# Another static order for TensorE in a gated cross-attention and mixture-of-experts kernel

## The chip, the core and the metric

The kernel runs on one core of a Trainium2 chip. The metric is the device time of one execution in microseconds (us); the median of three runs is given, and one further execution was profiled. Each engine (TensorE, VectorE, ScalarE, GpSimd, SyncE) works through its own list of instructions in order, and semaphores tie the lists together.

## The reference, cut to what matters

For 32 images with 100 queries of 128 channels and 1444 context rows of 64 channels, 16 heads of 8 channels:

```python
x = x + tanh(g_xattn) * xattn(layernorm(x), ctx_512, Wq, Wkv, Wo)
x = x + tanh(g_ffn) * ffn(layernorm(x), wqkv, w1, w2)
# xattn: softmax(Q K^T / sqrt(8)) V per head, then Wo
# ffn: 8 experts, top 2 by an attention-like router, silu(a) * g
```

Only the first line and the router of the second lie in the stretch that the change touches. The experts run after it.

## The kernel before, in words

The loop over the images `i` = 0 to 31 fills some 1190 us of the execution, from about 96 to 1284 us. Each image has `KT` = 12 steps `m`. In TensorE's list a step is: four score matmuls (L1384, a "score group") for the first half of the heads, then what stands at position **a** of the plan; four score matmuls for the second half, then position **b**; sixteen products with V (L1398) for the two score groups of the step before; then position **c**. ScalarE takes the exponential of each score group (L780), and a score group waits for the exponential two groups earlier, since two pairs of PSUM banks hold them.

The plan (`schedule`, printed below) says what stands at a, b and c. The kinds of work are:

- `s`: a **maximum**. The softmax needs each row's maximum before its scores are made for good, so 39 bf16 matmuls an image (`SM`, L1287) make a rough score of one block each, and VectorE reduces it (L927). They run one image ahead: at image `i` the list holds maxima 13 to 38 of image `i+1` and 0 to 12 of image `i+2` (`AHEAD`). `MAXES` says how many stand at each position of each step.
- `m`: the turn of the finished maxima (L1292), which waits for the 39th maximum; VectorE splits it in two rows (L944, L946), and SyncE copies these into the score operand of the next image.
- `k`, `v`: **K steps** and **V steps**, two of each an image. A K step (L1265, four matmul passes, image `i+2`) fills two banks, which ScalarE copies out (L697); ScalarE then rounds (L706), and GpSimd makes the lower parts (L606 to L611, 12 instructions an image). A V step (L1276, twelve passes, image `i+1`) fills two banks too, which ScalarE copies (L719, L722).
- `o`, `y`: the gathering of the finished image's output (L1300) and the product with Wo (L1306), with VectorE work behind each (L952, L956; L962, L907).
- `n`, `r`, `c`: turn, router product and counting for a group of four finished images.

All of these share three PSUM banks, 4 to 6, in turn (`lay_out`). A K or V step takes two. In TensorE's list each use waits until what held its bank before has been read out: a maximum waits for VectorE's reduction of the one three banks back, or for ScalarE's copy of a K or V step.

VectorE follows the same plan in the same order: at each step the reductions of positions a, b, c, and only then the layer-norm and routing steps that `STEPS` puts at this step (`l1` to `l11`, `r1` to `r30`). These come in groups of four images: with group `g` = images 4g to 4g+3, image 4g+4 has `l1` to `l6` at steps 4 to 9 and `l7` at step 11; image 4g+5 has `l8` to `l11` at steps 0 to 3, `n` and `r` at steps 5 and 7, and `r1` to `r4` at steps 8 to 11; image 4g+6 has `r5` to `r21` at steps 0 to 10, one or two a step, and `c` at 11; image 4g+7 has `r22` to `r30` at steps 1 to 9. `l11` is the long one: four instructions on line 1020 and one on 1023.

GpSimd's list for image `i` is: the block operand of image `i+2` (L595, once the maxima of image `i` have all been made, which is at step 7 of image `i-1`), the lower parts of K, then now and then a root for the layer norm and the scatters of routed rows. SyncE's list is: the two maximum rows of an image (L500), the context of the image two ahead once both V steps on that buffer are made (L454), and, once the score groups of the image two before are done, the 6 copies of K and 12 of Q that stack the operands (L486, L493).

Of the kernel before, what the change touches and what calls it, by code (L numbers as in the profile page):

```python
# [47 lines left out]
KT = -(-NK // 128)  # L48
# [37 lines left out]


AHEAD = 13
MAXES = [(2, 1)] * KT
for _m in (1, 7, 10):  # L90
    MAXES[_m] = (2, 2)
assert sum(map(sum, MAXES)) == SM


# [5 lines left out]
def schedule():  # L100

    plan, steps = {}, {}

    def put(i, m, pos, *what):
        plan.setdefault((i, m, pos), []).extend(what)

    def then(i, m, group, *names):
        steps.setdefault((i, m), []).extend((group, name) for name in names)

    for i in range(B):  # L110
        if i >= 1:
            put(i, 1, "b", ("o", i - 1, 0))
            put(i, 3, "a", ("y", i - 1, 0))
        if i + 1 < B:
            put(i, 9, "a", ("m", i + 1, 0))
            put(i, 6, "c", ("v", i + 1, 0))
            put(i, 8, "c", ("v", i + 1, 1))
        if i + 2 < B:
            put(i, 2, "c", ("k", i + 2, 0))
            put(i, 4, "c", ("k", i + 2, 1))  # L120
        done = AHEAD
        for m in range(KT):
            for pos, count in zip("ab", MAXES[m]):
                for n in range(done, done + count):
                    b, at = (i + 1, n) if n < SM else (i + 2, n - SM)
                    if b < B:
                        put(i, m, pos, ("s", b, at))
                done += count
    for g, group in enumerate(GROUPS):
        at = group[-1] + 1  # L130
        if g < A_LAST:
            for m, names in enumerate((["l1"], ["l2"], ["l3"], ["l4"], ["l5"], ["l6"]), 4):
                then(at, m, g, *names)
            then(at, 11, g, "l7")
            for m, names in enumerate((["l8"], ["l9"], ["l10"], ["l11"]), 0):
                then(at + 1, m, g, *names)
            put(at + 1, 5, "a", ("n", g, 0))
            put(at + 1, 7, "a", ("r", g, 0))
            for m, name in ((8, "r1"), (9, "r2"), (10, "r3"), (11, "r4")):
                then(at + 1, m, g, name)  # L140
            names = ROUTE_1[4:]
            for m in range(11):
                take, names = names[:2 if m % 2 == 0 else 1], names[2 if m % 2 == 0 else 1:]
                then(at + 2, m, g, *take)
            assert not names
            last = at + 3
            put(at + 2, 11, "a", ("c", g, 0))
            for m, name in enumerate(ROUTE_2, 1):
                then(last, m // 2 if g == A_LAST - 1 else m, g, name)
        elif g == A_LAST:  # L150
            for m, names in ((5, ["l1", "l2"]), (6, ["l3", "l4"]), (7, ["l5", "l6"]), (8, ["l7", "l8", "l9"]),
                             (9, ["l10", "l11"])):
                then(at, m, g, *names)
            put(at, 10, "a", ("n", g, 0))
            put(at, 11, "a", ("r", g, 0))
    return plan, steps


PLAN, STEPS = schedule()
FIRST = [("k", 0, n) for n in (0, 1)] + [("s", 0, n) for n in range(SM)] + [("k", 1, 0), ("k", 1, 1)] \  # L160
    + [("m", 0, 0)] + [("s", 1, n) for n in range(4)] + [("v", 0, 0), ("v", 0, 1)] \
# [1376 lines left out]
```

## Time and profile before

| | us |
|---|---|
| median of three runs | 1518.17 (1515.47 to 1521.86) |
| the profiled execution | 1517.92 |
| its span, first to last instruction | 1515.4 |
| TensorE matmuls busy | 1313.3 |
| VectorE busy | 1056.3 |
| ScalarE busy | 864.2 |
| GpSimd busy | 575.9 |

The page gives each engine's busy time, the wait tables, and the chain of work that ended last; 72% of that chain is TensorE. An image's stretch in the tables below runs from its first score group to the next image's. A matmul's printed length reaches to its modelled end, which overlaps the next one's start, so the distance between two starts, not the printed length, is what an instruction costs.

### The profile page before, as it was taken

The numbers are of one execution on the slowest core, as the hardware profiler recorded it, in microseconds if no ns is written. First come the engines' busy times: TensorE is split into PE (matmuls) and PEld (weight loads), VectorE is DVE, ScalarE is ACT, GpSimd is POOL, SyncE is SP. The second block draws the span as 40 slices with busy tenths as digits, with TensorE's granted clock in tenths as the row PEclk, the third lists the DMA queues.
The fourth block names the chain that finished last, engine by engine and source line by source line (L and its number), as shares of the span: only waits on it lengthen the run. The fifth ranks groups of instructions, "written<-read, shape, count | busy, mean of one in ns | idle before, by whom it ended". The sixth has DMA issues, their size and how long they took to land.

```text
span 1515.4 us, 34796 instructions
## 1 busy us (share of the span) xinstructions
PE 1313.3 (87%) x13120; PEld 792.6 (52%) x13121; DVE 1056.3 (70%) x2250; ACT 864.2 (57%) x1421; POOL 575.9 (38%) x576
## 2 busy tenths in 40 slices
PE   2789999899989898989899989998999899089991
PEld 1235555555555555555555555555555556057771
DVE  6967677787778787777788778887878772433333
ACT  2246666566656565666566656665666567044440
POOL 6054333432533253335333633353335302623331
PEclk9779999999999999999999999999999999589996
DMA  5456555565655565556555655565656553211114
GB/s 113 47 71 77 75 74 74 74 74 74 85 74 74 74 86 74 74 74 85 74 74 74 85 74 74 74 86 74 75 74 85 74 64 116 63 46 49 50 47 139
DMA packets 94802, 114.63 MB, mean 76 GB/s; under 512 B 38420, under 2 KB 63636, under 8 KB 94530
## 3 DMA queue, kind: packets, MB, share of 16 engines
q1 hardware_dynamic: 89250, 104.49, 50.1%
q0 software_dynamic: 5408, 8.15, 2.3%
q8 instruction: 99, 1.62, 0.6%
q14 instruction: 45, 0.37, 0.1%
HBM read 26.09 MB, written 10.30 MB: 24 GB/s over the span
## 4 chain that ended last, share of the span: by engine, by line
PE 72%; DVE 10%; issue 7%; ACT 6%; POOL 2%; DMA 2%; SPq 1%; DVEq 0%; ACTq 0%; POOLq 0%
PE ps L1398 19%; PE ps L1384 16%; PE ps L1287 16%; PE ps L1449 5%; PE ps L1276 4%; PE ps L1265 4%; PE ps L1300 4%; DVE maxes L927 3%; ACT k_full L697 2%; POOL sorted_rows L582 1%; DVE choice L1020 1%; PE ps L1458 1%; ACT v_ones L719 1%; DVE xn L894 1%; DVE v_ones L1221 1%
## 5 line engine op out<-in xcount | busy, mean ns | idle before, releaser
L927 DVE TENSOR_REDUCE maxes<-ps 128x1 f32<-128x482 f32 (+3 forms) x1248 | 747.3, 650 | 174.5 <-PE ps L1287 166.6
L780 ACT ACTIVATE probs<-ps 128x800 f32<-128x800 f32 (+1 forms) x768 | 622.6, 837 | 233.7 <-PE ps L1384 231.3
L1287 PE MATMUL ps<-k_hi,q_block 128*128 128x482 bf16 (+3 forms) x1248 | 416.0, 383 | 40.8 <-ACT v_ones L722 14.9
L1384 PE MATMUL ps<-q_stack,k_stack 98*128 98x200 bf16 (+1 forms) x3072 | 400.2, 253 | 9.4 <-issue 7.6
L1384 PEld LDWEIGHTS ps<-q_stack,k_stack 98*128 98x128 bf16 (+1 forms) x3072 | 256.8, 102 | 205.1 <-issue 114.3
L1398 PE MATMUL ps<-probs,v_ones 128*32 128x200 f32 x6144 | 346.3, 343 | 1.8 <-issue 1.8
L606 POOL TENSOR_TENSOR k_mid<-k_full,k_hi 128x361 bf16<-128x361 f32 x128 | 112.4, 878 | 564.1 <-ACT k_hi L706 551.8
L1398 PEld LDWEIGHTS ps<-probs,v_ones 128*32 128x32 f32 x6144 | 161.6, 110 | 147.1 <-issue 59.5
L1287 PEld LDWEIGHTS ps<-k_hi,q_block 128*128 128x128 bf16 (+1 forms) x1248 | 114.7, 100 | 124.3 <-DVE maxes L927 41.5
L697 ACT ACTIVATE k_full<-ps 128x722 f32<-128x722 f32 (+1 forms) x84 | 50.7, 628 | 122.9 <-PE ps L1265 98.6
L611 POOL TENSOR_TENSOR k_lo<-k_rest,k_mid 128x361 bf16<-128x361 f32 x128 | 113.0, 883 | 10.0
L608 POOL TENSOR_TENSOR k_rest<-k_full,k_hi 128x361 f32<-128x361 f32 x128 | 112.9, 882 | 0.0
L595 POOL TENSOR_TENSOR q_block<-q_part,hmask 128x1600 bf16<-128x1600 bf16 x32 | 91.9, 2872 | 28.6 <-PE ps L1287 28.4
L719 ACT ACTIVATE v_ones<-ps 128x256 f32<-128x256 f32 (+1 forms) x128 | 50.0, 434 | 81.8 <-PE ps L1276 81.8
L582 POOL DMA_INDIRECT expert_out<-v_ones,t_dest x57 | 55.2, 969 | 105.9 <-DVE v_ones L1226 102.3
L582 POOL DMA_INDIRECT sorted_rows<-choice,place x64 | 64.0, 1000 | 80.1 <-DVE place L1131 53.6
L1265 PE MATMUL ps<-ctx,wk 64*128 64x361 f32 x256 | 62.4, 563 | 33.7 <-DVE maxes L927 23.3
L1449 PE MATMUL ps<-k_stack,v_ones 128*128 x228 | 82.8, 487 | 8.2 <-DVE v_ones L1221 5.5
L1221 DVE TENSOR_TENSOR v_ones<-v_ones,ps 128x352 f32<-128x352 f32 x57 | 29.7, 521 | 62.5 <-ACT v_ones L847 62.5
L1276 PE MATMUL ps<-wv,ctx 64*128 64x128 f32 (+1 forms) x768 | 61.6, 293 | 10.1 <-DVE maxes L927 8.0
L1276 PEld LDWEIGHTS ps<-wv,ctx 64*128 64x128 f32 (+1 forms) x768 | 48.1, 184 | 31.0 <-DVE maxes L927 27.8
L847 ACT ACTIVATE v_ones<-ps 128x352 f32<-128x352 f32 x57 | 26.4, 463 | 53.3 <-PE ps L1449 53.3
(143 smaller groups left out, 987.2 us busy)
## 6 DMA issues: line engine op xcount, KB each, us to landing
k_stack<-k_hi SPq DMA_DIRECT2D x96, 361.0 KB, 8.2
k_stack<-k_mid SPq DMA_DIRECT2D x64, 361.0 KB, 14.9
ctx<-in_ctx_t SPq DMA_DIRECT2D x64, 180.5 KB, 3.2
k_stack<-k_lo SPq DMA_DIRECT2D x32, 361.0 KB, 17.4
q_stack<-q_part SPq DMA_DIRECT2D x384, 12.5 KB
v_ones<-sorted_rows SPq DMA_DIRECT2D x57, 65.0 KB, 1.9
k_stack<-expert_out SPq DMA_DIRECT2D x16, 200.0 KB
k_stack<-in_w_t SPq DMA_DIRECT2D x1, 2816.0 KB, 9.8
```

What stands on the lines that cost most here:

```text
L582: pool.indirect_dma_start(dst, bass.IndirectOffsetOnAxis(ap=where, axis=0), src, None) \
L606: pool.tensor_tensor(k_mid[:, par, of], k_full[:, of], k_hi[:, par, of], ALU.subtract) \
L608: pool.tensor_tensor(k_rest[:, of], k_full[:, of], k_hi[:, par, of], ALU.subtract) \
L611: pool.tensor_tensor(k_lo[:, par, of], k_rest[:, of], k_mid[:, par, of], ALU.subtract) \
L780: act.activation(probs[0:r, u % 4, :].rearrange("p (a n) -> p a n", a=2), ps[0:r, 2 * (u % 2):2 * (u % 2) + 2, 0:CT], ACT.Exp).then_inc(ex ...
L927: dve.tensor_reduce(maxes[0:r, b % 2, t, c:c + 1], ps[0:r, BANKS["s", b, n][0], 0:CH[c]], AX.X, ALU.max).then_inc(sm_taken, 1)
L1265: mm = pe.matmul(ps[:, banks[h], 0:QUARTER], wk[half, :], ctx[half, b % 2, c * QUARTER:(c + 1) * QUARTER], start=True, stop=True)
L1276: mm = pe.matmul(ps[0:r, banks[h], at_:at_ + D], ctx[rows, b % 2, t * 128:t * 128 + r], wv[rows, :], start=True, stop=True)
L1287: pe.matmul(ps[0:r, BANKS["s", b, n][0], 0:CH[c]], rows, k_hi[:, b % 2, CO[c]:CO[c] + CH[c]], start=True, stop=True).then_inc(sm_made, 1)
L1384: mm = pe.matmul(ps[0:r, 2 * (u % 2) + n // 2, (n % 2) * PW:(n % 2 + 1) * PW], k_stack[0:KROWS, i % 2, hp, at_:at_ + r], q_stack[0:KROWS, ...
L1398: mm = pe.matmul(ps[32 * n:32 * n + 32, OB, half * PW:(half + 1) * PW], v_ones[:, i % 2, t, 4 * half + n, :], probs[:, u % 4, n * PW:(n + ...
L1449: mm = pe.matmul(ps[:, 2 * par + n, 0:F], t_x[:, par, :], w1[:, bass.ds(e * (2 * F) + n * F, F)], start=True, stop=True)
```

## The change

`MAXES` gets a third number, for position c, behind the products with V. Each step still has 2 to 4 maxima and an image 39. The K steps move from 2c and 4c to 2c and 3c, the V steps from 6c and 8c to 7c and 10c, the turn of the maxima from 9a to 8c, and the product with Wo from 3a to 3b. Within a position the plan keeps the order in which `schedule` puts things, so at 3c, 7c the K or V step stands ahead of that position's maximum. Which of the three banks each use gets follows from the new order. Nothing is added to or taken from any engine's work.

```diff
-MAXES = [(2, 1)] * KT
-for _m in (1, 7, 10):
-    MAXES[_m] = (2, 2)
+MAXES = [(1, 1, 1), (2, 1, 1), (1, 2, 0), (0, 2, 1), (0, 3, 0), (2, 1, 1),
+         (2, 1, 1), (0, 2, 1), (0, 3, 0), (0, 3, 1), (0, 2, 0), (0, 1, 2)]
...
-            put(i, 3, "a", ("y", i - 1, 0))
+            put(i, 3, "b", ("y", i - 1, 0))
...
-            put(i, 9, "a", ("m", i + 1, 0))
-            put(i, 6, "c", ("v", i + 1, 0))
-            put(i, 8, "c", ("v", i + 1, 1))
+            put(i, 8, "c", ("m", i + 1, 0))
+            put(i, 7, "c", ("v", i + 1, 0))
+            put(i, 10, "c", ("v", i + 1, 1))
...
-            put(i, 4, "c", ("k", i + 2, 1))
+            put(i, 3, "c", ("k", i + 2, 1))
...
-            for pos, count in zip("ab", MAXES[m]):
+            for pos, count in zip("abc", MAXES[m]):
```

Written out, with maxima numbered within their image and `P` for the products with V, steps 3 to 8 of an image without group work were, before, `23 24 (after y) | 25 | P`, `26 27 | 28 | P K2`, `29 30 | 31 | P`, `32 33 | 34 | P V1`, `35 36 | 37 38 | P`, `0 1 | 2 | P V2`; a bar stands for a score group. They are now `| y 23 24 | P K2 25`, `| 26 27 28 | P`, `29 30 | 31 | P 32`, `33 34 | 35 | P 36`, `| 37 38 | P V1 0`, `| 1 2 3 | P m`. A K or V step waits for the two banks ahead of it in the ring: K2 before for maxima 26 and 27 and now for y and 23, V1 before for 32 and 33 and now for 36 and 37, V2 before for 0 and 1 and now for 7 and 8. In an image with `n` at step 5 the ring shifts by one from there on.

## Rows read from the trace of the kernel before

**Rows 1.** Windows, one image each: length, busy us (x instructions) by engine, clock, DMA, GB/s.

```profile
847.54:882.82 35.28, 34.04 (x383) 20.15 (x379) 27.89 (x54) 24.03 (x35) 21.81 (x20) 1.00 0.65 88
882.82:924.66 41.84, 37.66 (x394) 22.69 (x391) 30.63 (x59) 24.60 (x39) 13.32 (x13) 0.92 0.54 67
924.66:962.50 37.84, 35.20 (x392) 21.20 (x389) 32.25 (x65) 24.75 (x38) 13.13 (x13) 1.00 0.59 74
```

**Rows 2.** Who waited for whom, TensorE, 130 to 1260 us: us in all, times, longest.

```profile
PE ps L1265 <- DVE maxes L927: 22.7, 13, 3.1
PE ps L1287 <- ACT v_ones L722: 14.0, 29, 0.5
PE ps L1287 <- ACT k_full L697: 11.5, 53, 0.3
...
PE ps L1276 <- DVE maxes L927: 7.4, 6, 1.2
...
PE ps L1287 <- ACT v_ones L719: 7.6, 24, 0.3
```

**Rows 3.** Timeline, image 20, step 0, TensorE and VectorE: start, length, instruction [idle before].

```profile
847.54 0.52 PE L1384 MATMUL ps<-q_stack,k_stack 98*128 98x200 bf16 x4
847.90 0.57 PE L1287 MATMUL ps<-k_hi,q_block 128*128 128x482 bf16 x2
...
849.77 0.52 PE L1384 MATMUL ps<-q_stack,k_stack 98*128 98x200 bf16 x4
...
848.31 1.79 DVE L927 TENSOR_REDUCE maxes<-ps 128x1 f32<-128x482 f32 x3 [0.43 <-PE ps L1287]
```

**Rows 4.** Timeline, image 20, TensorE: first and second K step, both V steps.

```profile
856.31 0.88 PE L1265 MATMUL ps<-ctx,wk 64*128 64x361 f32 x4
...
862.15 0.88 PE L1265 MATMUL ps<-ctx,wk 64*128 64x361 f32 x4
...
863.91 0.38 PE L1287 MATMUL ps<-k_hi,q_block 128*128 128x482 bf16 x1 [0.20 <-ACT k_full L697]
...
867.81 0.94 PE L1276 MATMUL ps<-wv,ctx 64*128 64x128 f32 x12
...
869.72 0.39 PE L1287 MATMUL ps<-k_hi,q_block 128*64 128x482 bf16 x1 [0.32 <-ACT v_ones L719]
```

**Rows 5.** Timeline, image 21: the step l11 on VectorE, then TensorE behind it.

```profile
895.58 3.12 DVE L1020 TENSOR_SCALAR choice<-xs,ln 100x256 f32<-100x256 f32 x4
...
899.37 1.78 DVE L927 TENSOR_REDUCE maxes<-ps 128x1 f32<-128x480 f32 x3
...
900.73 1.57 PE L1265 MATMUL ps<-ctx,wk 64*128 64x361 f32 x4 [3.10 <-DVE maxes L927]
```

**Rows 6.** One line by itself (min/median/max ns); timeline, image 20, VectorE and GpSimd.

```profile
L991 DVE TENSOR_SCALAR ln<-ln x9: 153/814/823, 257.7 to 1293.8; 100x4 f32<-100x4 f32 x7, 100x3 f32<-100x3 f32 x1, 100x1 f32<-100x1 f32 x1
...
862.39 0.63 DVE L986 TENSOR_TENSOR ln<-stats 100x4 f32<-100x4 f32 x1
...
865.47 0.77 DVE L988 TENSOR_TENSOR ln<-stats 100x4 f32<-100x4 f32 x1
...
868.05 0.82 DVE L991 TENSOR_SCALAR ln<-ln 100x4 f32<-100x4 f32 x1
...
859.50 0.88 POOL L606 TENSOR_TENSOR k_mid<-k_full,k_hi 128x361 bf16<-128x361 f32 x1 [3.05 <-ACT k_hi L706]
...
867.98 0.87 POOL L606 TENSOR_TENSOR k_mid<-k_full,k_hi 128x361 bf16<-128x361 f32 x1
```

**Rows 7.** Timeline, image 22: a routing step on VectorE and GpSimd beside it.

```profile
949.59 1.79 DVE L1045 TENSOR_TENSOR route<-route,pick 100x32 f32<-100x32 f32 x1
...
948.48 2.86 POOL L595 TENSOR_TENSOR q_block<-q_part,hmask 128x1600 bf16<-128x1600 bf16 x1 [0.53 <-PE ps L1287]
```

**Rows 8.** Timeline, image 20, SyncE: the DMA issues behind the second V step.

```profile
877.89 1.18 SPq L454 DMA_DIRECT2D ctx<-in_ctx_t  x2
881.94 1.98 SPq L486 DMA_DIRECT2D k_stack<-k_hi  x3
```

## The prediction

> **What bounds the kernel now.** I read the windows by image first, then TensorE's waits, then the timelines at each wait. In an image whose group work is light, TensorE's matmuls fill 34.04 of 35.28 us, VectorE 27.89, ScalarE 24.03 and GpSimd 21.81 [rows 1]: TensorE bounds the loop, and what can be won is the time in which it waits for one of three PSUM banks. The reader should see three kinds of image. With 35.28 as the plain one, the image that holds `l11` takes 41.84, at a mean granted clock of 0.92, and the one that holds `r5` to `r21` takes 37.84 [rows 1]. This pattern of four comes seven times. The waits by name are of two kinds: many small ones of maxima behind ScalarE's copies of K and V, 14.0 + 11.5 + 7.6 = 33.1 us in 106 waits, and few long ones of K and V steps behind VectorE, up to 3.1 and 1.2 us [rows 2].
>
> Durations that I use: a score group costs .36 (847.54 to 847.90), a step with three maxima 2.23 (847.54 to 849.77) [rows 3], and so a maximum about .21 and the products with V about .88. A maximum is reduced .41 after its start; three reductions follow each other in 1.79, of which the last is .65 by itself, so they start .57 apart [rows 3]. A bank opens .78 after its reduction began: the second of the three at 899.37 begins at 899.94, and the K step that waits for it starts at 900.73 [rows 5]. Behind a K step the banks open 1.76 after its start, behind a V step 1.91 [rows 4].
>
> **Small waits that go (A).** The printed idle time understates them: a maximum prints .37 long but costs .21, so .16 more is lost at each. 33.1 + 106 x .16 = 50 us over the 29 images of that window. In the new order I walked one image without group work by these durations. What still waits: K1 at 2c for maximum 21, .10; K2 at 3c for maximum 23, which is reduced behind `y` and its statistics, .27; maximum 26 for ScalarE's copy of K2, .10; maximum 1 of the next image but one for the first V step's copy, .15; the rest about .05. Sum .67, over 29 images 19 us. A is -50 + 19 = -31 us. The cover for this: with V1 at 7c only maximum 0 and two score groups (.21 + .72) stand between V1 and the first maximum that needs its bank, but the copy takes ScalarE 1.91 from V1's start and V1 itself .9, so .1 to .2 stays open. A maximum directly behind the products with V does not occur before; a K step and a score group there cost no more than the drain that any order pays once. I take 0; at the worst I allow .05 for each of nine such maxima an image, 14 us.
>
> **A new wait at the first V step (B).** V1 now waits for maxima 36 and 37, and VectorE reduces 37 only behind the group step of step 6. Count from the start of step 4. Maximum 26 starts at .72 and is reduced from 1.13; twelve more reductions at .57 lie between, with three group steps of together X, so the reduction of 37 begins at 1.13 + 11 x .57 + X = 7.40 + X and V1 may start at 8.18 + X. TensorE reaches V1 at 9.16 (steps 4 to 7: 2.23 + 2.45 + 2.45 + 2.03). The wait is X - .98. In the old order V1 waited for 33 and was free. For images with `l1` to `l3` the trace has .63 + .77 + .82, with .15 for the second half of `l3`: X = 2.4, wait 1.4 [rows 6]. But the same line takes .153 at the least [rows 6], so X may be .6 and the wait 0; and up to a full GpSimd instruction of .88 each, X = 2.8, wait 1.8. Which end? Each of these steps ends when the GpSimd instruction beside it ends: 868.05 + .82 = 868.87 against 867.98 + .87 = 868.85 [rows 6]. GpSimd starts 3.19 after K1's start (856.31 to 859.50) [rows 4, 6], and goes on every .83 to .95. In the new order K1 starts 4.3 before step 4, so GpSimd starts at -1.1 and has instructions ending near 3.2, 5.9 and 8.5, while VectorE reaches the three steps near 2.9, 5.5 and 8.2: .3 to .4 each, X = 1.3, wait .3. I take .4, nearer to that than to the old durations, for the 20 images of the three kinds with a step there: B is +8 us, bounds 0 and 36.
>
> **The image with `r5` to `r21` (C).** V2 at 8c waited up to 1.2, 7.4 us in all [rows 2], because the routing step at step 7 took 1.79 while GpSimd built a block operand from 948.48 to 951.34 [rows 7]. V2 now stands at 10c, two steps away: -7. VectorE is fuller in these images (32.25 us [rows 1]), and its steps at 0, 2 and 10 now sit in front of maxima 17, 21 and 8 that are wanted early: .25 + .25 + .3 each, seven images, +5. C is -2.
>
> **The image with `l11` (D).** `l11` holds VectorE 3.79 us (895.58 to 899.37) [rows 5]. Queued behind it are maxima 26 to 28; K2, which waited 3.10 for them [rows 5], now goes ahead of `l11`. The first to suffer is maximum 29 at step 5: the reduction of 25 starts .2 after step 4 begins, `l11` .78, that of 26 at 4.57, its bank opens at 5.35, and TensorE is there at 2.59. Wait 2.76, then .36 for maximum 30 and .36 for `n`, 3.5 in all against 3.1: +.4 x 7 = +3 us. I leave the clock's share as it is: an idle stretch of 2.8 is nearest to the 3.10 behind which it fell.
>
> **What moves and costs nothing.** The turn of the maxima ahead of the products of step 9 comes one score group earlier, so the two DMAs of the maximum rows go out no later. The second V step ends two steps later, and SyncE sends the context of the next image only then: two DMAs, issued before at 877.89, 4 us ahead of the 18 stacking copies at 881.94 [rows 8], now right in front of them. The stacking goes out perhaps 1 us later, and has the rest of a 35 us image to land; the context is wanted some 10 us after. If that cover were gone, K1 would wait for it. ScalarE, with both K copies, both roundings and four exponentials in steps 3 and 4, is through some 5.7 us after K1's copy starts, in the time of two steps and a half.
>
> **Sum.** -31 + 8 - 2 + 3 = -22 us. The profiled execution took 1517.92 (span 1515.4 and 2.5 around it), .25 less than the median 1518.17: 1517.9 - 22 = 1496.
>
> **The rivals.**
> 1. The clock holds through `l11`. The idle time is cut by a maximum at 2.76. The image takes 41.84 - 35.28 = 6.56 more, 3.10 of it idle [rows 1, 5]; the rest holds `n`, `r` and the clock, of which the K step alone shows .69 (1.57 against .88) [rows 4, 5]. I take 2.5, times 7: 1496 - 17 = 1479. Against it: the idle stretch is hardly shorter.
> 2. A routing step meets the block operand. `r14` at step 6 is reached near 8.3 to 9.2, and GpSimd turns to its 2.86 us operand near 9.5 [rows 7]. If it is caught, V1 waits some 2.5 more in seven images: 1496 + 17 = 1513, no change that can be told. That a VectorE step can stand through a whole GpSimd instruction, the row of 1.79 shows. The Trainium skill, page "SBUF — State Buffer", section "Who interferes with whom", says the same as a rule against this change: GpSimd and a VectorE instruction with two inputs in SBUF share a lock, the first holds it for the whole instruction, the other blocks fully. By that rule 1513 is the time wherever the block operand gets in first; the traced row agrees.
> 3. Slower: the V step's wait takes the clock. One place, V1 at 7c, with all three group steps at the long end of [rows 6]: wait 1.8 instead of .4, and if each such idle time lowers the clock, 2.5 more. 20 x (1.4 + 2.5) = 78: 1496 + 78 = 1574. It decides from an idle time of which the clock falls; 3.10 did it (0.92), the 1.2 of the image at 37.84 did not (1.00) [rows 1, 2]. Without the clock the same wait gives 1496 + 28 = 1524, which is B's long end and no change that can be told.
> 4. The order does not do what it says: each small wait that goes comes back at the next use of the ring, as three banks and VectorE's order are unchanged: 1518.
>
> **How the numbers follow.** My forecast has .56, of which .04 lies above 1510.6 at B's long end; the first rival has .10, the second .11, the third .13, the fourth .10. Measurement can tell about 0.5%, 7.6 us, from no change: faster is below 1510.6, slower above 1525.8. Faster: .52 + .10 = .62; no change: .04 + .11 + .10 = .25; slower: .13. B's bounds alone move the sum from 1488 to 1524, and the 14 us of A lie within. The range goes from below the first rival, 1476, to 1520, with no more than the third rival and the outer ends of the others left out.
>
> **What would show it.** A: TensorE's waits of maxima for ScalarE fall from 33.1 to about 10 us. B: a wait of V steps for VectorE near .3 to .5 in three of four images, and group steps of .3 to .4 beside GpSimd. C: no wait at the second V step over .4. D: a wait near 2.8 of maximum 29, none of K2 over .4, and the clock near 0.92 in that image. Plain images near 34.6 us, that with `l11` near 41. I am wrong if V1 waits over 1 us, if K1 waits for the context, or if exponentials hold score groups up.

## The result and the profile after

The changed kernel takes 1464.19 us (median of 4 runs, 1461.5 to 1465.35); beside it the kernel before took 1516.82. The ratio is 0.9649, interval 0.9616 to 0.9681. The forecast was 1496 with a range from 1476 to 1520: the direction is right, the size is not. The gain is 53 us where 22 were forecast, and the time lies below the range. The profiled execution took 1461.5 us, its span is 1459.0, so 56.4 us below the span of before.

In the trace of after most lines of code are one lower than before: a score group is L1383, a maximum L1286, its reduction L926, the products with V L1397, the K steps L1264, the V steps L1275, `l11` L1019.

One window for each kind of image, which answer to [rows 1] in the same columns: images 20, 21 and 22.

```profile
810.32:844.00 33.68, 33.51 (x379) 20.25 (x378) 26.46 (x53) 23.78 (x36) 21.92 (x20) 1.00 0.68 95
844.01:884.43 40.42, 36.72 (x391) 21.73 (x390) 31.00 (x59) 24.53 (x40) 13.19 (x13) 0.96 0.57 70
884.43:919.93 35.50, 35.02 (x390) 21.25 (x389) 29.37 (x65) 24.57 (x38) 13.09 (x13) 1.00 0.66 84
```

In the plain image TensorE is now busy for 33.51 of 33.68 us: .17 idle where it was 1.24. The image with `l11` went from 41.84 to 40.42, that with `r5` to `r21` from 37.84 to 35.50.

TensorE's waits from 130 to 1215 us, to be held against [rows 2]: us in all, times, longest:

```profile
PE ps L1286 <- DVE maxes L926: 22.3, 12, 3.0
PE ps L1264 <- DVE maxes L926: 4.5, 26, 0.2
PE ps L1397 <- issue: 4.2, 4, 1.9
...
PE ps L1275 <- DVE maxes L926: 1.1, 7, 0.2
```

No wait of a maximum for a copy of ScalarE is listed any more; the 33.1 us in 106 waits are gone. (Waits below some .15 us stand in none of these tables; they show only in the distance between starts.) The long waits of the K step behind `l11` are now waits of a maximum, and V steps wait for almost nothing.

Timeline of TensorE in image 20 (start, length, instruction, idle time before), which answers to [rows 3, 4]: both K steps, step 4, the first V step, the turn `m`:

```profile
819.08 0.88 PE L1264 MATMUL ps<-ctx,wk 64*128 64x361 f32 x4
...
822.39 0.88 PE L1264 MATMUL ps<-ctx,wk 64*128 64x361 f32 x4 [0.17 <-DVE maxes L926]
...
823.41 0.85 PE L1383 MATMUL ps<-q_stack,k_stack 98*128 98x200 bf16 x8
...
832.86 0.94 PE L1275 MATMUL ps<-wv,ctx 64*128 64x128 f32 x12
...
836.31 0.28 PE L1291 MATMUL ps<-idn,neg_max 128*13 128x128 f32 x1
836.43 0.85 PE L1383 MATMUL ps<-q_stack,k_stack 98*128 98x200 bf16 x8
```

Only the second K step prints a wait. Behind `m` the next instruction starts .12 later.

VectorE in the same image, steps 4 to 6; it answers to [rows 6]:

```profile
826.32 0.30 DVE L985 TENSOR_TENSOR ln<-stats 100x4 f32<-100x4 f32 x1
826.54 2.51 DVE L926 TENSOR_REDUCE maxes<-ps 128x1 f32<-128x480 f32 x4
828.96 0.29 DVE L987 TENSOR_TENSOR ln<-stats 100x4 f32<-100x4 f32 x1
829.18 2.34 DVE L926 TENSOR_REDUCE maxes<-ps 128x1 f32<-128x482 f32 x4
831.44 0.43 DVE L990 TENSOR_SCALAR ln<-ln 100x4 f32<-100x4 f32 x1
...
831.95 1.22 DVE L926 TENSOR_REDUCE maxes<-ps 64x1 f32<-64x482 f32 x2
```

From start to start the group steps `l1` to `l3` delay the reductions by .22 (826.32 to 826.54), .22 and .51. The reduction of maximum 37 starts at 831.95, 8.54 after step 4 began at 823.41.

Image 21 with `l11`, as in [rows 5]; first VectorE:

```profile
857.38 0.66 DVE L926 TENSOR_REDUCE maxes<-ps 128x1 f32<-128x482 f32 x1 [0.81 <-PE ps L1286]
857.96 3.65 DVE L1019 TENSOR_SCALAR choice<-xs,ln 100x256 f32<-100x256 f32 x4
...
862.26 3.69 DVE L926 TENSOR_REDUCE maxes<-ps 128x1 f32<-128x480 f32 x6
```

and TensorE beside it:

```profile
856.15 0.88 PE L1264 MATMUL ps<-ctx,wk 64*128 64x361 f32 x4
...
862.97 0.38 PE L1286 MATMUL ps<-k_hi,q_block 128*128 128x480 bf16 x1 [3.00 <-DVE maxes L926]
863.53 0.38 PE L1286 MATMUL ps<-k_hi,q_block 128*128 128x482 bf16 x1 [0.19 <-DVE maxes L926]
864.10 0.56 PE L1311 MATMUL ps<-idn,choice 100*128 100x100 f32 x4 [0.19 <-DVE maxes L926]
...
865.19 1.56 PE L1397 MATMUL ps<-probs,v_ones 128*32 128x200 f32 x16
...
869.14 0.89 PE L1397 MATMUL ps<-probs,v_ones 128*32 128x200 f32 x16
```

The reduction at 857.38 is that of maximum 25, which now stands at 3c, behind the second K step; only after it does `l11` begin, 1.81 after that K step. Maximum 29 then idles TensorE for 3.00 us, and after the idle time the same products with V take 1.56 instead of .89. From 864.9 to 868.5 the granted clock is .53, nearly all of it the lower of the two levels, 1.2 GHz; then it comes back. It fell in all seven images of this kind. Their mean granted clock is .92 in three and .96 in four of them; before it was .92 in five and .96 in two.

Image 22, the routing step and the DMA issues, as in [rows 7, 8]. VectorE and GpSimd:

```profile
905.94 0.40 DVE L1085 SCALAR_TENSOR_TENSOR route<-chosen,route 100x32 f32<-100x32 f32 x1
...
909.15 0.97 DVE L1044 TENSOR_TENSOR route<-route,pick 100x32 f32<-100x32 f32 x1
910.05 1.77 DVE L926 TENSOR_REDUCE maxes<-ps 128x1 f32<-128x482 f32 x3
...
907.22 2.86 POOL L594 TENSOR_TENSOR q_block<-q_part,hmask 128x1600 bf16<-128x1600 bf16 x1
```

The three maxima of step 9, in image 20 and in image 22:

```profile
837.12 0.80 PE L1286 MATMUL ps<-k_hi,q_block 128*128 128x482 bf16 x3
...
911.55 1.21 PE L1286 MATMUL ps<-k_hi,q_block 128*128 128x482 bf16 x3
```

SyncE in image 20:

```profile
841.87 1.19 SPq L453 DMA_DIRECT2D ctx<-in_ctx_t  x2
843.16 2.00 SPq L485 DMA_DIRECT2D k_stack<-k_hi  x3
```

`r16` still meets the block operand (.97 instead of 1.79). No listed wait comes of it, but the starts show one: the reductions of maxima 1 to 3 begin behind it, at 910.05, so the turn `m` is split later, and the three maxima of step 9, the last of which needs the bank of the turn, take 1.15 from their first start to the next products with V (911.55 to 912.70) where image 20 has .73 (837.12 to 837.85). Five of the seven images of this kind lose .34 to .41 there. `r14`, at 905.94, is through before GpSimd turns to the operand at 907.22. The context goes out right ahead of the stacking, as foreseen, and no K step waited for it in these images.

### The profile page after: what moved, and what is told of

Same layout as the page of the kernel before. It is cut to its first block, busy times and chain, and to the rows that moved or that the text cites. A ratio compares the mean times of both kernels' runs of the same rounds, so it can differ in the third digit from the quotient of the medians.

```text
span 1459.0 us, 34795 instructions
## 1 busy us (share of the span) xinstructions
PE 1299.4 (89%) x13120; PEld 792.2 (54%) x13121; DVE 1028.3 (70%) x2250; ACT 855.8 (59%) x1421; POOL 573.7 (39%) x576
## 4 chain that ended last, share of the span: by engine, by line
PE 74%; DVE 14%; issue 5%; DMA 2%; POOL 2%; ACT 2%; SPq 1%; DVEq 0%; ACTq 0%; POOLq 0%
PE ps L1397 18%; PE ps L1286 17%; PE ps L1383 17%; DVE maxes L926 6%; PE ps L1448 5%; PE ps L1275 4%; PE ps L1299 4%; PE ps L1264 4%; DVE choice L1019 2%; POOL sorted_rows L581 2%; PE ps L1457 1%; DVE v_ones L1220 1%; DVE xn L893 1%; SPq L545 1%; ACT v_ones L846 1%
## 5 line engine op out<-in xcount | busy, mean ns | idle before, releaser
L926 DVE TENSOR_REDUCE maxes<-ps 128x1 f32<-128x482 f32 (+3 forms) x1248 | 748.7, 648 | 170.6 <-PE ps L1286 166.3
L779 ACT ACTIVATE probs<-ps 128x800 f32<-128x800 f32 (+1 forms) x768 | 613.9, 839 | 261.2 <-PE ps L1383 255.8
L1286 PE MATMUL ps<-k_hi,q_block 128*128 128x482 bf16 (+3 forms) x1248 | 412.2, 384 | 28.3 <-DVE maxes L926 25.8
L1383 PE MATMUL ps<-q_stack,k_stack 98*128 98x200 bf16 (+1 forms) x3072 | 363.3, 252 | 1.7 <-ACT probs L779 1.5
L1397 PE MATMUL ps<-probs,v_ones 128*32 128x200 f32 x6144 | 348.1, 343 | 4.5 <-issue 4.5
L1383 PEld LDWEIGHTS ps<-q_stack,k_stack 98*128 98x128 bf16 (+1 forms) x3072 | 271.7, 102 | 97.3 <-issue 44.2
L1397 PEld LDWEIGHTS ps<-probs,v_ones 128*32 128x32 f32 x6144 | 161.7, 109 | 160.1 <-issue 73.2
L1286 PEld LDWEIGHTS ps<-k_hi,q_block 128*128 128x128 bf16 (+1 forms) x1248 | 111.0, 100 | 178.3 <-DVE maxes L926 102.0
L1264 PE MATMUL ps<-ctx,wk 64*128 64x361 f32 x256 | 58.9, 531 | 16.2 <-DMA ctx<-in_ctx_t 7.5
L1275 PE MATMUL ps<-wv,ctx 64*128 64x128 f32 (+1 forms) x768 | 61.7, 293 | 3.5 <-DVE maxes L926 1.8
L1275 PEld LDWEIGHTS ps<-wv,ctx 64*128 64x128 f32 (+1 forms) x768 | 48.1, 184 | 24.5 <-DVE maxes L926 18.8
```

Of the source, the lines that this page charges most:

```text
L779: act.activation(probs[0:r, u % 4, :].rearrange("p (a n) -> p a n", a=2), ps[0:r, 2 * (u % 2):2 * (u % 2) + 2, 0:CT], ACT.Exp).then_inc(ex ...
L926: dve.tensor_reduce(maxes[0:r, b % 2, t, c:c + 1], ps[0:r, BANKS["s", b, n][0], 0:CH[c]], AX.X, ALU.max).then_inc(sm_taken, 1)
L1264: mm = pe.matmul(ps[:, banks[h], 0:QUARTER], wk[half, :], ctx[half, b % 2, c * QUARTER:(c + 1) * QUARTER], start=True, stop=True)
L1275: mm = pe.matmul(ps[0:r, banks[h], at_:at_ + D], ctx[rows, b % 2, t * 128:t * 128 + r], wv[rows, :], start=True, stop=True)
L1286: pe.matmul(ps[0:r, BANKS["s", b, n][0], 0:CH[c]], rows, k_hi[:, b % 2, CO[c]:CO[c] + CH[c]], start=True, stop=True).then_inc(sm_made, 1)
L1383: mm = pe.matmul(ps[0:r, 2 * (u % 2) + n // 2, (n % 2) * PW:(n % 2 + 1) * PW], k_stack[0:KROWS, i % 2, hp, at_:at_ + r], q_stack[0:KROWS, ...
```

## The experiments

Two theories stand against each other in the first four runs. The first: the gain is that no maximum stands any more in the time in which ScalarE copies a K or V step. The second: the gain is VectorE's, as its group steps stand less behind GpSimd's instructions. The later runs take the costs that are left one by one. Every ratio is against the kernel before on the same chip, where it took 1515.3 to 1517.1 us; differences from after, in us, are between chips. Diffs are against after unless the text says otherwise.

### The maxima alone

```diff
-            put(i, 3, "b", ("y", i - 1, 0))
+            put(i, 3, "a", ("y", i - 1, 0))
-            put(i, 8, "c", ("m", i + 1, 0))
-            put(i, 7, "c", ("v", i + 1, 0))
-            put(i, 10, "c", ("v", i + 1, 1))
+            put(i, 9, "a", ("m", i + 1, 0))
+            put(i, 6, "c", ("v", i + 1, 0))
+            put(i, 8, "c", ("v", i + 1, 1))
-            put(i, 3, "c", ("k", i + 2, 1))
+            put(i, 4, "c", ("k", i + 2, 1))
```

> The new MAXES with position c, but K2, both V steps, m and y where they were (4c, 6c, 8c, 9a, 3a). Theory 1 (the gain is that no maximum stands in the 1.76 to 1.91 us in which ScalarE copies a K or V step): most of the gain, since positions a behind the V steps and behind K1 are empty by MAXES alone; left are .36 behind K2, .1 to .2 behind each V step, and in the images with r5 to r21 the wait of V2 for VectorE, which may grow to 2 us: 1475 to 1485. Theory 2 (the gain is VectorE's: routing and norm steps stand less behind GpSimd's instructions): K2 and V2 stand where they stood, so little changes: 1500 or more.

Measured: 1497.84 us, ratio 0.9875 (0.9858 to 0.9891). Neither theory had it. TensorE's waits, as above:

```profile
PE ps L1264 <- DVE maxes L926: 30.0, 35, 3.3
PE ps L1275 <- DVE maxes L926: 14.9, 44, 1.0
PE ps L1286 <- ACT k_full L696: 5.1, 24, 0.3
PE ps L1286 <- ACT v_ones L721: 1.7, 10, 0.2
```

The waits of maxima for copies fall from 33.1 to 6.8, but now the K and V steps themselves wait: the second K step, left at 4c, stands right behind the three maxima of 4b, and V steps wait 44 times. A plain image takes 34.9, .35 less than before. What ScalarE no longer causes, VectorE does: here the fourth rival is half true.

### The steps alone

Against before, with the third number of `MAXES` at zero:

```diff
-MAXES = [(2, 1)] * KT
+MAXES = [(2, 1, 0)] * KT
...
-            put(i, 3, "a", ("y", i - 1, 0))
+            put(i, 3, "b", ("y", i - 1, 0))
-            put(i, 9, "a", ("m", i + 1, 0))
-            put(i, 6, "c", ("v", i + 1, 0))
-            put(i, 8, "c", ("v", i + 1, 1))
+            put(i, 8, "c", ("m", i + 1, 0))
+            put(i, 7, "c", ("v", i + 1, 0))
+            put(i, 10, "c", ("v", i + 1, 1))
-            put(i, 4, "c", ("k", i + 2, 1))
+            put(i, 3, "c", ("k", i + 2, 1))
...
```

> The old MAXES (2 at a, 1 at b), but K2, V steps, m and y at their new places. Theory 1: two maxima at position a stand right behind K2, V1 and V2 again, so about 0.4 to 0.5 us is lost at each; won are the waits behind m and y and V2 away from the 1.79 us routing step: 1490 to 1500. Theory 2: the norm and routing steps meet GpSimd as in the new kernel, most of the gain stays: 1475 or less.

Measured: 1481.67 us, ratio 0.9762 (0.9738 to 0.9786): between the two. The waits:

```profile
PE ps L1287 <- ACT k_full L697: 13.6, 58, 0.3
PE ps L1287 <- ACT v_ones L722: 10.5, 29, 0.4
PE ps L1287 <- ACT v_ones L719: 9.2, 29, 0.3
```

The small waits sum to 33.3, as much as before: moving the steps alone takes none of them away, and a plain image still takes 35.4. The whole gain is in the image with `l11` (38.2, by 3.5 less) and in that with `r5` to `r21` (36.6, by 1.3 less). VectorE in image 21 shows why:

```profile
873.91 0.64 DVE L927 TENSOR_REDUCE maxes<-ps 128x1 f32<-128x482 f32 x1
874.47 3.12 DVE L1020 TENSOR_SCALAR choice<-xs,ln 100x256 f32<-100x256 f32 x4
```

and TensorE:

```profile
874.22 0.88 PE L1265 MATMUL ps<-ctx,wk 64*128 64x361 f32 x4
...
878.96 0.38 PE L1287 MATMUL ps<-k_hi,q_block 128*128 128x480 bf16 x1 [0.71 <-DVE maxes L927]
```

Here maximum 25 stands ahead of the second K step, so `l11` begins .25 after that step and not 1.81 after it, and the maximum that suffers waits .71, not 3.00. Behind so short a wait the clock held in six of the seven images.

So the parts alone give 19 and 35 us, and that these add up to the gain of the change is chance: in a plain image the maxima alone give .35, the steps alone nothing and both together 1.65, while in the image with `l11` the steps alone give 3.5 and both together about 1. The small waits go only when both are done, and the maxima's places give back in `l11` part of what the steps gain there.

### The V steps back in their old places

```diff
-            put(i, 7, "c", ("v", i + 1, 0))
-            put(i, 10, "c", ("v", i + 1, 1))
+            put(i, 6, "c", ("v", i + 1, 0))
+            put(i, 8, "c", ("v", i + 1, 1))
```

> The new kernel with V1 and V2 back at 6c and 8c. Theory 1: about 0.4 us an image is lost behind the V steps (+12), and V2 again waits for maxima behind the routing step of step 7 in seven images (+10): 1480 to 1490. Theory 2: the same +10 for V2, nothing else: 1474.

Measured: 1500.65 us, ratio 0.9894 (0.9878 to 0.9911), 36 us above after, more than either expectation. One row of the waits, 1.1 us in after, has grown:

```profile
PE ps L1275 <- DVE maxes L926: 18.9, 33, 0.9
```

The second V step stands at 8c right behind the three maxima of 8b and waits .54 for them in each plain image (34.5 us). The images with `r5` to `r21` take 37.05 and those with `l11` about 42. The V steps' places are thus worth some 36 us in this order of the maxima.

### Before, with the routing step moved off the block operand

Against before, `ROUTE_1[4:]` is dealt to steps 0 to 10 so that `r16` comes later; nothing else is changed:

```diff
-                take, names = names[:2 if m % 2 == 0 else 1], names[2 if m % 2 == 0 else 1:]
+                n = (2, 1, 2, 1, 2, 1, 2, 0, 2, 2, 2)[m]
+                take, names = names[:n], names[n:]
```

> The kernel before, with the routing step r16 one step later (8 in place of 7, r18 to 9), so that it no longer meets GpSimd's block operand. Theory 1: only V2's wait of 1.2 us in six or seven images goes: 1509. Theory 2: the meeting of routing steps and GpSimd is most of the matter: below 1500.

Measured: 1507.0 us, ratio 0.9937 (0.992 to 0.9953), 10 us less, near the 1509 expected of the removal alone; the second theory expected less than 1500. The image goes from 37.84 to 36.5, and V2's wait of 1.2 is gone from the waits, while the small ones stay (14.0, 11.4, 7.6). So that the routing step was what V2 waited for, with its 7.4 us, is shown.

### `l11` in pieces

`l11` is split into its four instructions and the small copy, `p0` to `p4`; `p4` goes to step 10 of the image ahead, `l8` to `l10` to step 0, `p0` to `p3` to steps 1 to 4, and `n` from 5a to 5b:

```diff
-            for m, names in enumerate((["l8"], ["l9"], ["l10"], ["l11"]), 0):
+            then(at, 10, g, "p4")
+            for m, names in enumerate((["l8", "l9", "l10"], ["p0"], ["p1"], ["p2"], ["p3"]), 0):
                 then(at + 1, m, g, *names)
-            put(at + 1, 5, "a", ("n", g, 0))
+            put(at + 1, 5, "b", ("n", g, 0))
...
```

> The new kernel with l11's five VectorE instructions spread: the copy to step 10 of the image before, l8 to l10 at step 0, one of the four others at each of steps 1 to 4, and n one position later (5b). Theory 1: what the image with l11 costs over a plain one, 40.4 against 33.7, is the block of 3.9 us behind which maximum 26 stands (2.9 idle, then the clock) and 1.3 us of n and r; in single pieces they are hidden: -5.4 x 7 = -38, 1426. Rival: VectorE's work is the same and comes back as waits of K1, K2 and V1: 1445 or more.

Measured: 1437.93 us, ratio 0.9479 (0.942 to 0.9539), 26 us below after and between the two expectations. The image with `l11` takes 36.8 and its clock does not fall. VectorE in that image:

```profile
839.12 0.41 DVE L1040 TENSOR_SCALAR choice<-xs,ln 100x256 f32<-100x256 f32 x1
...
845.88 0.93 DVE L1040 TENSOR_SCALAR choice<-xs,ln 100x256 f32<-100x256 f32 x1
...
848.43 1.06 DVE L1040 TENSOR_SCALAR choice<-xs,ln 100x256 f32<-100x256 f32 x1
```

The same instruction takes .4 in steps 1 and 2, ahead of GpSimd's work on K (which begins at 844.01 in this image), and .93 and 1.06 in steps 3 and 4 beside it. `n` now waits 1.17 in every such image (8.1 us in 7 waits), for a reduction that stands right behind the last piece (849.41); that is most of what the run misses of 1426.

### GpSimd's work beside `l11` made short

The lower parts of K are worked out on 45 of each 361 columns from image 2 on, so that part of the computation is left out; the order is that of after:

```diff
-                        of = slice(h * HALF + c * QUARTER, h * HALF + (c + 1) * QUARTER)
+                        of = slice(h * HALF + c * QUARTER, h * HALF + (c + 1) * QUARTER if b < 2 else h * HALF + c * QUARTER + 45)
```

> The new kernel with GpSimd's lower parts of K made on 45 of 361 columns from image 2 on, so that part of the computation is left out and GpSimd's instructions are short. Theory 1, with the lock that VectorE and GpSimd share: l11's four instructions fall from about 0.95 to 0.4 us each, the idle time before maximum 29 from 2.9 to about 1, and the clock holds: -(1.9 + 1.6) x 7 = -25, 1439. Rival: l11 is long by itself, and GpSimd's instructions only lie beside it: 1460 to 1464.

Measured: 1432.42 us, ratio 0.9443 (0.9384 to 0.9502), 7 us below the lower expectation. All instructions of `l11` by themselves, minimum, median and maximum in ns, in this kernel:

```profile
L1019 DVE TENSOR_SCALAR choice<-xs,ln x31: 395/410/545, 278.2 to 1186.3; 100x256 f32<-100x256 f32 x31
```

and in after:

```profile
L1019 DVE TENSOR_SCALAR choice<-xs,ln x28: 864/964/1031, 277.5 to 1147.9; 100x256 f32<-100x256 f32 x28
```

In image 21 `l11` with its small copy goes from 4.40 us (857.96 to 862.36) to 1.46 (840.33 to 841.79), so two thirds of its length are GpSimd beside it. Without that no wait of maximum 29 is listed, the clock holds in all seven images with `l11`, and the image takes 35.9. The length that the trace shows for `l11` is not its own.

### Step 6 made longer

To ask whether a wait of the first V step brings the third rival, two further reductions of 482 columns stand on VectorE ahead of the group steps of step 6, in 19 images:

```diff
...
+                    if m == 6 and 4 <= i < 30 and i % 4 != 1:
+                        for n in (0, 1):
+                            done(dve.tensor_reduce(spare_max[:, n:n + 1], xs[:, 0:482], AX.X, ALU.max))
```

> The new kernel with two more reductions on VectorE (482 columns each, 1.1 us together, into a spare tile) behind the maxima of step 6, in 19 images without l11. My prediction's step B: V1 stands right behind them, its bank opened only 0.1 us ahead of it, so 1.0 us of wait each, +19: 1483. Its third rival, that such a wait takes the clock too: +2.0 to 2.5 more each, 1520 to 1530. If there is more slack than I read: 1464 to 1470.

Measured: 1487.49 us, ratio 0.979 (0.9725 to 0.9854), 23 us above after. That this is near the 1483 expected of V1's wait without the clock is partly luck: V1 waits .6 to 1.0 in fourteen of the nineteen images, and there the clock stays at its upper level. That makes some 11 us. Another ten come of images 10 and 14, where V1 waits 3.42 and 3.09; they are 4.8 and 5.7 longer than in after. VectorE and GpSimd in image 10:

```profile
476.66 2.78 DVE L1086 SCALAR_TENSOR_TENSOR route<-chosen,route 100x32 f32<-100x32 f32 x1
...
476.53 2.86 POOL L595 TENSOR_TENSOR q_block<-q_part,hmask 128x1600 bf16<-128x1600 bf16 x1
```

and TensorE:

```profile
480.37 0.94 PE L1279 MATMUL ps<-wv,ctx 64*128 64x128 f32 x12 [3.42 <-DVE maxes L927]
...
483.79 1.56 PE L1401 MATMUL ps<-probs,v_ones 128*32 128x200 f32 x16
```

GpSimd is into its block operand .13 before `r14` starts, and `r14` ends with it after 2.78; in image 14 it is caught later and takes 1.90. In the four other images it takes .19, in three of them although it starts only .01 to .03 us ahead of the operand. V1 waits 3.42 and 3.09 in the two images, and there the clock falls. That is the second rival, and with it what the third one fears, a wait of V1 that costs the clock, though at more than its 1.8 us. The Trainium skill, page "SBUF — State Buffer", section "Who interferes with whom", says that the engine that first has the shared ports keeps them for its whole instruction while the other stands; the 2.78 beside 2.86 agrees. In after `r14` ends .88 ahead of the operand (906.34 to 907.22), in image 14 .26: the rival was avoided by less than a microsecond.

### Three of the four pieces of `l11` ahead of GpSimd

As `l11` in pieces, but with the last two pieces one step earlier; the diff is against that kernel:

```diff
-            for m, names in enumerate((["l8", "l9", "l10"], ["p0"], ["p1"], ["p2"], ["p3"]), 0):
+            for m, names in enumerate((["l8", "l9", "l10"], ["p0"], ["p1", "p2"], ["p3"]), 0):
```

> As with l11 spread, but its third piece one step earlier (two pieces at step 2, the last at step 3), since n waited 1.15 us for the last piece, which met GpSimd at step 4. Theory 1: n finds it done, images with l11 fall from 36.8 to about 35.5: -1.2 x 7, 1429. Rival: the two pieces at step 2 are paid by K1, or n waits for the maxima in any case: 1438.

Measured: 1432.38 us (1429.94 to 1434.6), ratio 0.9454 (0.9424 to 0.9483), between the expectations; the fastest kernel here that computes everything, 32 us below after. Its pieces by themselves, and one image of this kind:

```profile
L1040 DVE TENSOR_SCALAR choice<-xs,ln x28: 405/408/946, 273.4 to 1119.7; 100x256 f32<-100x256 f32 x28
```

```profile
826.40:862.30 35.90, 35.07 (x391) 21.12 (x389) 28.88 (x58) 24.62 (x40) 13.14 (x13) 1.00 0.61 78
```

Three pieces of each image now take .41, the last one, beside GpSimd, .87 to .95; `n` waits for next to nothing (1.2 us in 7 waits), and the clock stays at 1.00.

### Maximum 25 ahead of the second K step

```diff
-MAXES = [(1, 1, 1), (2, 1, 1), (1, 2, 0), (0, 2, 1), (0, 3, 0), (2, 1, 1),
+MAXES = [(1, 1, 1), (2, 1, 1), (1, 2, 0), (0, 3, 0), (0, 3, 0), (2, 1, 1),
```

> The new kernel with maximum 25 at 3b in place of 3c, all else as it is. With the old MAXES and the new steps the image with l11 took 38.2 us, with the new ones 40.4: there l11 began 0.25 us after K2, here 1.8 us after it, because VectorE must first reduce 25, which TensorE makes behind K2. Theory 1: the place of 25 sets how much of l11 is covered; idle 2.9 falls to about 1.5 and the clock holds in most of the seven images, -20, while K2 waits for maximum 24 in all images, +14: 1458. Rival: l11 costs what it lasts, only the +14: 1476.

Measured: 1451.58 us (1450.02 to 1460.4), ratio 0.9595 (0.9554 to 0.9635), 13 us below after and below both expectations. The image with `l11`, here image 17, in the columns of [rows 1]:

```profile
695.30:732.50 37.20, 35.30 (x391) 21.23 (x390) 30.05 (x59) 24.36 (x38) 13.18 (x13) 1.00 0.61 76
```

With `l11` begun earlier the image takes 37.2, the wait inside it is .96, and the clock holds in five of seven. In the two images in which it fell, behind the same wait, the image takes 38.8: there the clock alone costs 1.6 us. The price is at the second K step: it waits .35 in every image, for the reduction of maximum 24 (its bank is one of the two that it takes), K waits sum to 11.1 instead of 4.5, and a plain image takes 34.0 to 34.5. That maximum 25 at 3c is what made `l11` late is thereby shown.

## Why the prediction was right in direction and wrong in size

The mechanism was right, that the small waits go and the image with `l11` keeps its long one, but the largest term of the sum was mis-sized. By kinds of image:

| step | forecast, us | measured, us | from |
|---|---|---|---|
| A | -31 | -51 | plain images 35.3 to 33.65, 31 images |
| B | +8 | 0 | V1's wait: 1.1 in all |
| C | -2 | -5 | that image lost 2.4, .75 more than a plain one, 7 times |
| D | +3 | +5 | that image lost 1.0, .65 less than a plain one, 7 times |
| none | 0 | -6 | waits named "issue", whole span: 11.9 to 5.4 |
| sum | -22 | -57 | the span: -56.4 |

**A, the step that failed.** The removal of the small waits (-50 + 19) was mis-sized: it gave 1.65 in a plain image, where -31 us over 29 images is 1.07. Image 20 shows where, from the starts. The price of a printed wait was right: printed idle and .16, in four places .35 + .36 + .48 + .68 = 1.87, where the starts give .34 + .36 + .48 + .68 = 1.86. But the wait table does not list a stretched start that prints no idle time, .16 at the last maximum of step 10 (879.08 to 879.75 for two maxima ahead of the products with V, where 852.66 to 853.17 is the rule); it is there in every image. And the table's 106 waits in 29 images are 3.7 each, as ten images lack one of the four. So 2.02 went in image 20 and not 50 / 29 = 1.72. On the other side .42 is left and not .67: the second K step .19 where I walked to .27, maximum 26 .09, maximum 1 .14, and the first K step waits for nothing. That is .55 an image. Also the gain was counted for the 29 images of the window and not for the 31 that have it, another 2 us. The -51 of the table takes all 31 images for plain ones. Counted by waits instead (106 at their price, .16 more and .42 less in each image, and two images more) A is some -46. D is then some +3, as five images with `l11` are among the ten that lack a wait, and the sum -54. The 14 us that I allowed for maxima behind the products with V came to nothing: a maximum there costs .21 like any other (816.55 to 816.76 for the one behind step 1 of image 20).

**B** was a wait by a formula that holds: X - .98 (with eleven reductions from 26 to 37, as its sum has it; the twelve of its words is a slip). Only X, the delay by the three group steps, was .22 + .22 + .51 = .95 and not 1.3, so the wait is nil. The reduction of 37 began 8.54 after step 4, by 8.70 forecast; V1 came at 9.45, by 9.16 forecast. The bank opened some .1 us ahead of it. That the group steps would end with GpSimd's instructions, and so be .3 to .4 and not .6 to .8, was right: `l1` ends at 826.62 and GpSimd's instruction beside it at 826.60. The run with step 6 made longer shows how near the other case lay: 1.2 us more on VectorE cost .8 in a plain image.

**C.** The 7 us of V2 are there, as the run with the routing step moved in the old order shows by itself (10 us in all, 1.3 in that image). Of what was to be given back at maxima 17, 21 and 8 (.8 an image, which is 5.6 and not 5) hardly anything came there. Some 2 us came elsewhere and from the step that the prediction had out of the way: `r16` beside the block operand, .4 at step 9 in five images.

**D.** Maximum 29 waits 3.00 where 2.76 was forecast, 30 and `n` follow as forecast with .19 printed and .16 more each. The clock fell as forecast, but its share did not stay: .92 holds in three of the seven images, the other four have .96. Images at .96 are some .8 us shorter than those at .92 (40.3 against 41.1 in after), so two images more at .96 give some 1.6 us back, which hides part of what D costs.

**The rivals.** The first, the clock holding, did not happen. In the runs that shorten the wait the image with `l11` goes from 41 to 36 or 37, wait and clock together; the clock alone is the 1.6 us of the run with maximum 25 moved, where the rival took 2.5. The second occurred only where step 6 was made longer, and then as described. The third did not occur as it stands: no run has its wait of 1.8 at V1. The waits of .6 to 1.0 kept the clock, those of 3.09 and 3.42 lost it, and the length of one wait alone does not decide between: behind a wait of .96 the clock fell in two images of seven, and in the kernel before it fell behind V2's 1.22 in image 10 and not behind the other five waits of that length. What the fourth says of the small waits is true of the maxima moved alone.

**Open.** The waits named "issue", in which TensorE waits for nothing that the profile shows, last .2 to 3.3 us. Images 14 and 30 have one in every kernel here, the others move from kernel to kernel. Some 6 us of the gain are theirs; no run was made to settle why. What decides whether the clock falls behind a wait of about 1 us is open too.

## What to carry to other kernels

Price a wait from start to start in one whole period, not from a wait table: the table left out .16 us of each image before, 5 us of the miss, and .4 us of five images after. With three banks, of which a K or V step takes two, at most one maximum should stand right behind such a step and at most two fresh ones right ahead of it. The maxima alone moved the time from ScalarE's copies to VectorE's reductions, the steps alone left it with the copies, so test both halves and their union. A block of vector work ahead of reductions that are wanted soon belongs in pieces and at a time when GpSimd is idle, as its traced length may be half somebody else's.

## What the runs showed of the hardware that was not expected

One of the four instructions of `l11`, with 256 elements a partition, takes .41 us by itself and .86 to 1.06 beside GpSimd's instructions of .87 us and more, as the runs with GpSimd's work short and with the pieces moved show from both sides. I had used `l11`'s 3.79 us as a property of `l11`. The trace of before held the sign: the shortest of these instructions took .405, the median one .958.

The clock's price is paid outside of the wait: behind 3.00 and 3.42 us of idle time the products with V took 1.56 instead of .89, behind .71 and .96 eleven of fourteen images kept the full clock. Cutting the wait in the image with `l11` therefore gave more than the wait: 40.4 to 35.9 us, 4.5 for waits of 3.4 us printed and 3.9 by the starts.
